# Packed tile numbers, a gated edge loop in pairs, and node stages written out

## The edit

- Tile numbers: four six-bit numbers are packed into one word in the setup (`packs`). `Tiles` loads 16 words once in 64 steps, and takes each step's number out with a shift and a mask into a register of its own.
- Gated loop: two steps a turn. Edge features of even and odd steps lie on partitions 0 to 63 and 64 to 127, and so do the weights; the two edge matmuls are cut into 256 columns and alternate between the halves. The rings hold 8 steps in place of 4, and each engine's order is set for a pair.
- Node stages are written out tile by tile (`every_step`, or a loop over `t`). ScalarE does part of the scaling by `rstd` with a `shift` of -mean times rstd; projection 1's copy to `xn` is on GpSimd; projection 2's norm, gain and offset take two instructions in place of three.
- The residual `2 * xn + be2`, made at the start of `last_nodes` before, is made on GpSimd during attention loop 2. The last scaling is shared by VectorE and ScalarE.

```diff
+class Tiles:
+
+
+    def __init__(self, eng, name, packs):
+        self.eng, self.name, self.packs = eng, name, packs
+        self.regs = [eng.alloc_register(f"{name}{i}") for i in range(2 * CH)]
+        self.known = {}
+        self.group = -1
+
+    def of(self, s):
+        if s not in self.known:
+            count = len(self.regs)
+            g = s // PACKED
+            if g // count != self.group:
+                self.group = g // count
+                self.eng.load(self.regs, self.packs[0:1, self.group * count:(self.group + 1) * count])
+            out = self.eng.alloc_register(f"{self.name}at{s}")
+            at = s % PACKED
+            src = self.regs[g % count]
+            if at:
+                self.eng.reg_alu(out, src, BITS * at, ALU.logical_shift_right)
+                src = out
+            if at < PACKED - 1:
+                self.eng.reg_alu(out, src, (1 << BITS) - 1, ALU.bitwise_and)
+            self.known[s] = self.eng.snap(out, min_val=0, max_val=NT - 1)
...
+                four = k["tile_i"][:].rearrange("one (g t) -> one g t", t=PACKED)
+                link(nc.vector.tensor_copy(k["packs"][:], four[:, :, PACKED - 1]))
+                for t in reversed(range(PACKED - 1)):
+                    link(nc.vector.scalar_tensor_tensor(k["packs"][:], k["packs"][:], float(1 << BITS), four[:, :, t],
+                                                        ALU.mult, ALU.add))
...
-    RING = 4
+    RING = 8
     with ExitStack() as scope:
         xw = sb("g_xw", [P, RING, 2 * D], F32, scope)
-        eat = sb("g_eat", [P, RING, P], F32, scope)
+        eat = sb("g_eat", [P, RING // 2, P], F32, scope)
...
-        hot = sb("g_hot", [P, 2, P], F32, scope)
+        hot = sb("g_hot", [P, 4, P], F32, scope)
...
+                    sp.dma_start(eat[half:half + DE, s % RING // 2], a["ea64t"][:, bass.ds(rows.of(s), P)]
+                                 ).then_inc(ea_in[s % RING], 16)
...
-                def body(i):
-                    if i.live:
-                        pe.wait_ge(ea_in[i.slot(RING)], i.turns(RING) * 16)
-                        if i.back(2).live:
-                            pe.wait_ge(z_made, i.back(2).done)
-                        nc.tensor.matmul(edge_ps[:, i.slot(2)], eat[:, i.slot(RING)], k["wee"][:],
-                                         start=True, stop=True).then_inc(edge_made, 1)
-                    j = i.back(1)
-                    if j.live:
-                        pe.wait_ge(z_made, j.done)
-                        if j.back(2).live:
-                            pe.wait_ge(relu_made, j.back(2).done)
-                        for c in range(2):
-                            cols = slice(c * P, (c + 1) * P)
-                            last = nc.tensor.transpose(hid_ps[:, j.slot(2), cols], z[:, j.slot(2), cols], k["ident"][:])
-                        last.then_inc(turned, 1)
-                    j = i.back(2)
-                    if j.live:
-                        pe.wait_ge(relu_made, j.done)
-                        o = core_ps[:, j.slot(2), 0:D]
-                        for c in range(2):
-                            nc.tensor.matmul(o, rt[:, j.slot(2), c * P:(c + 1) * P], k["w2"][:, c], start=(c == 0), stop=False)
-                        nc.tensor.matmul(o, k["ones3"][:], k["b2s"][:], start=False, stop=True).then_inc(core_made, 1)
-                    j = i.back(3)
-                    if j.live:
-                        pe.wait_ge(msg_made, j.done)
-                        if j.back(2).live:
-                            pe.wait_ge(added, j.back(2).done)
-                        nc.tensor.matmul(sum_ps[:, j.slot(2), 0:D], hot[:, j.slot(2)], msg[:, j.slot(2)],
-                                         start=True, stop=True).then_inc(sum_made, 1)
-                every_step(body, U, STEPS, 3)
+                def edge_pair(s):
+                    for side in range(2):
+                        pe.wait_ge(ea_in[(s + side) % RING], (s // RING + 1) * 16)
+                    for c in range(2):
+                        cols = slice(c * D, (c + 1) * D)
+                        for side in range(2):
+                            rows = slice(side * DE, (side + 1) * DE)
+                            last = nc.tensor.matmul(edge_ps[:, side, cols], eat[rows, s % RING // 2], k["wee"][rows, cols],
+                                                    start=True, stop=True)
+                            if c == 1:
+                                last.then_inc(edge_made, 1)
+
+                def turn(s):
+                    pe.wait_ge(z_made, s + 1)
+                    for c in range(2):
+                        cols = slice(c * P, (c + 1) * P)
+                        last = nc.tensor.transpose(hid_ps[:, s % 2, cols], z[:, s % 2, cols], k["ident"][:])
+                    last.then_inc(turned, 1)
+
+                def core(s):
+                    pe.wait_ge(relu_made, s + 1)
+                    o = core_ps[:, s % 2, 0:D]
+                    for c in range(2):
+                        nc.tensor.matmul(o, rt[:, s % 2, c * P:(c + 1) * P], k["w2"][:, c], start=(c == 0), stop=False)
+                    nc.tensor.matmul(o, k["ones3"][:], k["b2s"][:], start=False, stop=True).then_inc(core_made, 1)
+
+                def total(s):
+                    pe.wait_ge(msg_made, s + 1)
+                    if s >= 2:
+                        pe.wait_ge(added, s - 1)
+                    nc.tensor.matmul(sum_ps[:, s % 2, 0:D], hot[:, s % 4], msg[:, s % 2], start=True, stop=True).then_inc(sum_made, 1)
+
+                for s in range(0, STEPS + 4, 2):
+                    if s < STEPS:
+                        edge_pair(s)
+                    if 2 <= s < STEPS + 2:
+                        core(s - 2)
+                    if 4 <= s:
+                        total(s - 3)
+                    if 2 <= s < STEPS + 2:
+                        core(s - 1)
+                        total(s - 2)
+                    if s < STEPS:
+                        turn(s)
+                        turn(s + 1)
...
+                for s in range(STEPS + 1):
+                    if s < STEPS:
+                        act.wait_ge(z_made, s + 1)
+                        nc.scalar.activation(gate[:, s % 4], z[:, s % 2, D:], ACT.Sigmoid).then_inc(gate_made, 1)
+                    if s % 2:
+                        for j in (s - 1, s):
+                            act.wait_ge(turned, j + 1)
+                            nc.scalar.activation(rt[:, j % 2], hid_ps[:, j % 2, 0:2 * P], ACT.Relu).then_inc(relu_made, 1)
...
+                def make_z(s):
+                    dve.wait_ge(edge_made, s + 1)
+                    dve.wait_ge(xw_in[s % RING], (s // RING + 1) * 16)
+                    if s >= 2:
+                        dve.wait_ge(gate_made, s - 1)
+                    nc.vector.tensor_tensor(z[:, s % 2], edge_ps[:, s % 2], xw[:, s % RING], ALU.add).then_inc(z_made, 1)
+
+                def message(s):
+                    nc.vector.tensor_scalar(hot[:, s % 4], k["node_row"][:], k["dl"][:, s:s + 1], None, ALU.is_equal)
+                    dve.wait_ge(core_made, s + 1)
+                    dve.wait_ge(gate_made, s + 1)
+                    nc.vector.tensor_tensor(msg[:, s % 2], core_ps[:, s % 2, 0:D], gate[:, s % 4], ALU.mult).then_inc(msg_made, 1)
+
+                def add(s):
+                    dve.wait_ge(sum_made, s + 1)
+                    if s:
+                        dve.wait_ge(added, s)
+                    row = tile_of(k["acc"], tiles.of(s), D)
+                    nc.vector.tensor_tensor(row, row, sum_ps[:, s % 2, 0:D], ALU.add).then_inc(added, 1)
+
+                for s in range(0, STEPS + 4, 2):
+                    if s >= 4:
+                        add(s - 4)
+                    if s < STEPS:
+                        make_z(s)
+                    if 2 <= s < STEPS + 2:
+                        message(s - 2)
+                    if s < STEPS:
+                        make_z(s + 1)
+                    if s >= 4:
+                        add(s - 3)
+                    if 2 <= s < STEPS + 2:
+                        message(s - 1)
...
+    def scalar(self, act):
+        nc, k, y = self.nc, self.k, self.y
+        act.wait_ge(self.known, 1)
+        for t in range(NT):
+            if t >= 4:
+                act.wait_ge(self.shifted, t - 3)
+            nc.scalar.activation(y[:, t % 4], k["acc"][:, t, 0:D], ACT.Identity, scale=k["rstd"][:, t:t + 1],
+                                 bias=k["shift"][:, t:t + 1]).then_inc(self.normed, 1)
+
+    def pool(self, pool):
+        nc, y = self.nc, self.y
+        for t in range(NT):
+            pool.wait_ge(self.normed, t + 1)
+            nc.gpsimd.tensor_tensor(y[:, t % 4], y[:, t % 4], self.gain[:], ALU.mult).then_inc(self.scaled, 1)
+
     def vector(self, dve):
         nc, k, y = self.nc, self.k, self.y
-
...
-        def body(i):
-            if i.live:
-                if i.back(4).live:
```

(123 more changed lines are left out.)

135 lines of the change are left out of this document (38 added, 97 removed).

## The program it belongs to

```
# layer 0, gated
ei  = concat(x[src], edge_attr_64)                  # 256 + 64
msg = sigmoid(ei @ Wg + bg) * (relu(ei @ W1 + b1) @ W2 + b2)
x   = norm(x + norm(segment_sum(msg, dst) + x) * gamma + beta)
# layer 1, twice GATv2 (4 heads of 128, then one head of 256)
m     = xl[src] + xr[dst] + edge_attr_4 @ We        # xl = x @ Wl, xr = x @ Wr
alpha = segment_softmax(sum(leaky_relu(m) * att), dst)
h     = segment_sum(alpha * xl[src], dst) + bias    # then norm * g + be, elu after the first
x     = norm(x + h + x)
```

## The kernel as it stood

| | us |
|---|---|
| median of 3 runs (lowest, highest) | 4018.4 (4017.45, 4022.43) |
| the profiled execution: time, span | 4019.61, 4017.4 |
| busy PE, DVE, ACT, POOL in the whole span | 3438.6, 3177.0, 2110.4, 2110.6 |
| gated edge loop | about 164 to 1200 |
| gated_nodes and projection 1 | about 1200 to 1375 |
| attention loop 1 | about 1375 to 2800 |
| attended_nodes | about 2800 to 2885 |
| projection 2 | about 2890 to 3015 |
| attention loop 2 | about 3015 to 3925 |
| last_nodes | about 3925 to 4018 |
| second-turn `acc` scaling L1399 at 3927.94, one record (others of it 0.46) | 14.10 |
| one head of attention loop 2, step to step, DVE L1320 from 3506.49 to 3515.61, five steps | 9.12 |
| DVE in a step of the gated loop: L671, L679, L682, L686 (mean, one) | 0.692, 0.411, 0.286, 0.423 |
| DVE in gated_nodes, from one L728 to the next tile's (1224.34 after 1223.27, start of L733) | 1.07 |
| POOL in gated_nodes, L749 (mean, one) | 0.836 |

### Its profile

The page is one execution under the profiler, slowest core; times in us unless marked ns, Lnnn a source line. Parts: engine busy times, 40 slices in busy tenths (PEclk is TensorE's granted clock), DMA queues, the critical chain, the costliest instruction groups (busy, mean ns, idle before and its releaser), DMA issues. The chain is left out here.

```text
span 4017.4 us, 91814 instructions
## 1 busy us (share of the span) xinstructions
PE 3438.6 (86%) x25032; PEld 2874.1 (72%) x25032; DVE 3177.0 (79%) x10861; ACT 2110.4 (53%) x8696; POOL 2110.6 (53%) x1927
## 2 busy tenths in 40 slices
PE   5499999999995699999999999999177999999990
PEld 2266666666662398999999999998056888888880
DVE  4566666666667698899889888888777888888887
ACT  0133333333332387888888887887334555555550
POOL 0533333333333487777777777774465444444443
PEclk8699999999997899999999999999598999999995
DMA  5544444444431488777888787775202333333331
GB/s 191 149 119 120 121 119 121 119 120 120 119 102 58 124 171 168 160 161 159 159 161 160 158 160 156 159 159 98 78 21 63 102 100 103 105 106 105 103 95 36
DMA packets 273064, 492.89 MB, mean 123 GB/s; under 512 B 73038, under 2 KB 123050, under 8 KB 272592
## 3 DMA queue, kind: packets, MB, share of 16 engines
q0 software_dynamic: 147008, 383.36, 41.9%
q1 hardware_dynamic: 114854, 90.80, 7.6%
q10 hardware_dynamic: 10730, 13.14, 1.0%
HBM read 455.09 MB, written 32.04 MB: 121 GB/s over the span
## 5 line engine op out<-in xcount | busy, mean ns | idle before, releaser
L1192 POOL DMA_INDIRECT t_xl<-d_xl,idx x832 | 804.2, 967 | 657.5 <-PE banks L1246 506.7
L1246 PE MATMUL banks<-t_xl,t_exps_t 128*128 128x128 f32 (+1 forms) x4160 | 740.4, 309 | 143.9 <-ACT t_exps_t L1279 143.5
L1273 ACT ACTIVATE t_exps<-banks,t_low 128x128 f32<-128x128 f32 x2080 | 729.0, 361 | 0.2
L610 POOL DMA_INDIRECT g_xw<-d_xw,idx x416 | 393.2, 945 | 635.1 <-DVE g_z L671 631.1
L1216 PE MATMUL banks<-t_leaky,att_col 128*128 128x128 f32 x4992 | 717.0, 280 | 0.0
L1199 POOL DMA_INDIRECT t_xl<-d_xr,idx x416 | 643.5, 1547 | 128.7 <-issue 125.7
L1216 PEld LDWEIGHTS banks<-t_leaky,att_col 128*128 128x128 f32 x4992 | 658.0, 191 | 20.4
L1308 DVE SCALAR_TENSOR_TENSOR acc<-acc,t_fade,banks 128x128 f32 (+1 forms) x2080 | 661.9, 367 | 1.3 <-issue 0.6
L1246 PEld LDWEIGHTS banks<-t_xl,t_exps_t 128*128 128x128 f32 x4160 | 530.1, 192 | 174.3 <-ACT t_exps_t L1279 169.0
L1265 ACT ACTIVATE t_slope<-banks 128x512 f32<-128x512 f32 (+1 forms) x832 | 410.2, 493 | 407.3 <-PE banks L1236 405.8
L1230 PE MATMUL banks<-ident,t_xl 128*128 128x128 f32 x2496 | 559.9, 278 | 34.6 <-DMA t_xl<-d_xr,idx 21.6
(11 more groups left out here) (191 smaller groups left out, 5820.3 us busy)
## 6 DMA issues: line engine op xcount, KB each, us to landing
t_dlb<-d_dl SPq DMA_DIRECT2D x104, 256.0 KB, 3.3
g_eat<-in_ea64t SPq DMA_DIRECT2D x416, 32.0 KB, 2.4
t_xl<-d_xl,idx POOLq DMA_INDIRECT x832, 4.2
t_ea<-d_ea SPq DMA_DIRECT2D x208, 36.0 KB
d_xw<-s_xws SPq DMA_DIRECT2D x26, 256.0 KB, 2.2
g_xw<-d_xw,idx POOLq DMA_INDIRECT x416
d_xl<-p_xls SPq DMA_DIRECT2D x26, 256.0 KB, 2.0
d_xr<-p_xr SPq DMA_DIRECT2D x26, 256.0 KB, 2.2
```

What stands on the lines that cost most here:

```text
L1192: nc.gpsimd.indirect_dma_start(out=xl[:, i.slot(RING)], out_offset=None, in_=k[f"d_xl{layer}"], in_offset=at).then_inc(xl_in[i.slot(RING)] ...
L1246: last = nc.tensor.matmul(sum_ps[:, j.slot(2), cols], exps_t[:, j.slot(2), h * P:(h + 1) * P], xl[:, j.slot(RING), cols], start=True, stop ...
L1273: last = nc.scalar.activation(exps[:, j.slot(2), cols], wide_ps[:, j.slot(2), cols], ACT.Exp, bias=low[:, j.slot(2), h:h + 1], accum_out=s ...
```

## Forecast, written ahead of the run

The edge loops were taken to set most of the time, each by its own engine pair. Savings of 112 + 70 + 85 + 49 - 5 = 311 us gave 3708 us, 8 in 10 within 3600 to 3850.

## Timing with the edit

The edit saved 3.7% of the run time.

The changed kernel takes 3868.38 us (median of 4 runs, 3866.95 to 3870.8) against 4018.03 us before: a ratio of 0.9626, 95% interval 0.9609 to 0.9643. That is 150 us less; 311 were forecast.

The account below looks back on a forecast made before the run.

Parts of the forecast that it names:

- the edge matmul of the gated loop on two halves of the array: Gated loop: half-width matmuls on different array halves overlap, saving 0.27 us a step, 112 us over 416 steps.
- five record slots for the pair: Gated loop: a pair's eight half-width records of 0.21 us fill five slots in place of eight, 0.64 us less.
- 0.1 us a pair: Gated loop: allowance for TensorE going between whole and half array, a cost no row showed.
- what the packed tile numbers give in the attention loops: Attention loops: rarer tile-number loads, with a shift and mask each step, give back 70 us in the first, 85 in the second.
- The second loop's 910 us: Attention loop 2: 2.19 us a step over 416 steps against 1.82 undisturbed; 85 of 150 us counted back.
- the 16-word load: Attention loops: 16 registers loaded once in 64 steps replace 52 eight-number loads that were said to make 86 us.
- The residual in the second loop: Attention loop 2: the residual's 52 GpSimd instructions may disturb VectorE, 5 us lost.
- Node stages: Stages outside the edge loops: scaling, normalizing loops, second projection, other loop entries and last store together save 49 us.
- the entry of the hardware loop: Head of the last stage: the 14.1 us scaling, taken as a loop's entry, goes, saving 13 us.
- The two normalizing loops: Node stages: longest work a tile changes from VectorE's 1.07 us to GpSimd's 0.84, saving 12 us together.
- a share of 10: Node stages: other loop entries and the last store, estimated together at 10 us saved.
- Projection 2: Second projection: one 0.69 us instruction less for each of 26 tiles, VectorE busy 102 of 135 us; 14 us saved.

## Review

### Why the prediction was right or wrong

The direction was right; the size was not: 3708 us forecast, 3868 measured, outside the range.

**Main cause of the gain: the edge matmul of the gated loop on two halves of the array.** It was forecast at 112 us and gave 93 (1035.5 to 942.3 us). The mechanism holds. With both matmuls put on the same 64 rows the kernel took 4049 us, 181 more; with the matmul over the whole array in the same paired schedule it took 3964 us, 96 more. TensorE is busy for 1034.8 of the loop's 1035.5 us before, so what it saves is the loop's. Two terms were off and partly cancelled: I counted five record slots for the pair, and the halves overlap fully, four slots; I allowed 0.1 us a pair for the change between whole and half array, and it costs about 0.41 (0.19 at the two edges around the matmuls, 0.22 among them). The Trainium skill (TensorEngine Tiling (Array Packing), Key Properties) says that tiles work in parallel and that a change of mode drains the engine; the overlap of 1.70 to 0.85 us agrees, and the 0.41 us fit a drain, though no run shows that it is one.

**The step that failed: what the packed tile numbers give in the attention loops.** I forecast 70 us back in the first loop and 85 in the second; 14 and -2 came. Three things were wrong in it.

- The shift and the mask were named and not priced. They stand behind the last wait of the chain from VectorE's `t_fade` to ScalarE's exponentials, and in a step of 3.17 us before, VectorE is busy 3.03, ScalarE 2.77, and TensorE's records leave no gap, so a delay in the chain lengthens the step. The ordinary step went from 3.17 to 3.28 us and from 1.82 to 1.90: 46 and 29 us over the loops, which ate most of what the rarer loads saved. With the same instructions, loads included, placed ahead of the waits the kernel took 3751.7 us, 117 us less, and the steps were 3.17 and 1.82 again. Of these 117 us 75 are the ordinary steps', from the shifts and masks; about 24 more are the loads' in the first loop. With the numbers loaded unpacked, eight a time, it took 3901 us. So the packing as written is worth 33 us, and the placement of its instructions costs 117. The forecast 155 us was nearly there to be had (12 + 117 = 129, with the residual's cost of 24, forecast apart, still in it), only not by this order of instructions.
- The second loop's 910 us began at a wrong mark. Projection 2 ends at 3066 us, not 3015; the loop lasts 850 us, and 416 undisturbed steps take 757, so that 93 us were in question and not 150. The count of instructions in the window would have shown it: the stretch I used holds 363 of projection 2's 520 matmul records.
- I forecast the 16-word load as nearly free, being rare. It costs 3 to 5 us each time in loop 1, about 24 us.

**The residual in the second loop** was forecast at 5 us lost. Leaving its 52 GpSimd instructions out gave 24 us. GpSimd has idle time there (busy 431 of 852 us), but of VectorE's small instructions with all inputs in SBUF those that overlap its own get slower (`t_low` 159 to 523 ns; 276 in the mean of all), and they lie on the chain.

**Node stages** were forecast at 49 us and gave 45 (6.4 + 24.8 - 10.3 + 24.4, less 0.2), by other parts than forecast: that the sum is close is luck. These parts are read from the two traces; no run undid them.

- last_nodes: 24.4. The 14.1 us instruction is gone, the normalizing loop went from 29 to 25 us, and the scaling with the last stores from 24 to 17. I had put the 14.1 us to the entry of the hardware loop and forecast 13 us for it. The size came true, but the trace of before speaks for another cause:

```profile
3927.57 14.19 POOL L1382 TENSOR_TENSOR xn<-xn,ln_offset 128x6656 f32<-128x6656 f32 x1 [18.93 <-ACT xn L1373]
3927.61 0.42 DVE L1404 BATCH_NORM_STATS2 st<-acc  x1
3927.94 14.10 DVE L1399 SCALAR_TENSOR_TENSOR acc<-acc,rden,ln_bias 128x256 f32 x1
```

  GpSimd's addition of the residual's offset runs from 3927.57 to 3941.76. VectorE's `bn_stats`, with one input in SBUF, takes its usual 0.42 us beside it. The scaling, with two, begins next and ends 0.28 us after GpSimd, at 3942.04. In the changed kernel this GpSimd instruction stands in the second loop, cut in 26. So moving the residual probably took about 14 us out of last_nodes and put 24 into the loop; no run leaves the hardware loop and moves the residual alone.
- The two normalizing loops: 12 us forecast; about 4 came in last_nodes and at most the 6.4 of gated_nodes. I took GpSimd's product at 0.84 us; beside VectorE's two-input add it takes 0.90, so a tile takes 0.87 in place of 1.07.
- Projection 1: 24.8, of which I had nothing but a share of 10. ScalarE now makes the next tile's scaled rows ahead, and TensorE no longer waits up to 1.8 us for VectorE's: a tile takes 3.65 us in place of 4.04 and 5.72 by turns, about 4.9 in the mean.
- Projection 2: 14 us gain forecast (one instruction of 0.69 us less on each of 26 tiles, which alone would be 18), 10 us lost. I took the busiest engine for the limit. A tile took about 6.25 us before, with no engine busy above 5.1 of it: a chain of engines waiting for each other sets it. GpSimd is on that chain, and its instructions got longer. The groups of POOL in projection 2, before and then after:

```profile
L1018 POOL TENSOR_SCALAR p_yb<-p_ya 128x512 f32<-128x512 f32 x26 | 43.3, 1666 | 15.9 <-DVE p_ya L1061 15.9
L1036 POOL TENSOR_TENSOR xr_parts<-p_left,xr_parts 128x256 f32 (+1 forms) x26 | 17.8, 687 | 0.0
```
```profile
L1056 POOL TENSOR_SCALAR p_yb<-p_ya 128x512 f32<-128x512 f32 x26 | 48.4, 1860 | 15.0 <-DVE p_ya L1089 15.0
L1074 POOL TENSOR_TENSOR xr_parts<-p_left,xr_parts 128x256 bf16<-128x256 f32 x26 | 27.0, 1042 | 0.0
```

The last row takes 1042 ns where it took 687, and the first 1860 where it took 1666. The last one runs beside the first of VectorE's affine instructions, which has two inputs in SBUF where the one in its place had one. A tile takes 6.85 us. That the two inputs are the cause was not tested by a run.

The sum of the parts is 93 + 14 - 2 + 45 = 150 us.

### What to carry to other kernels

Where several engines are within a few tenths of a microsecond of the step, ask of every added register instruction which wait it stands behind: moving the same loads, shifts and masks ahead of the waits was worth 117 us of 3868, more than the packing (33). When one instruction is far longer than others of its line, look at what the other engines run in that time before giving it a cause. A matmul that fills half the array's rows can share the array with its neighbour, but price the way into half-array form and back (0.41 us here) and gather several matmuls for one such visit. Before a stage's time is set against a step's, cut the trace at the stage's own instructions and check their count.

### What the runs showed of the hardware that was not expected

- The overlap of the two halves does not hang on alternating order. With both matmuls of one half ahead of both of the other, the pair's eight records still took 1.07 us (805.50 to 806.57). The two records that signal the end of a step's edge matmuls, the fourth and the eighth in the program, are the last two to start in all 208 pairs, within 0.05 us of each other. So the second half's first three records start ahead of the first half's last, and each half works through its own records.
- GpSimd work in its idle time is not free for VectorE: 52 instructions of 0.6 to 0.8 us, 36 us of GpSimd time, cost the loop 24 us. Before the change one GpSimd instruction of 14.19 us stood beside a VectorE record of 14.10 us that elsewhere takes 0.46.
- Loading 16 words into registers delayed loop 1's chain by 3 to 5 us, and eight words by 1.6 us, when they stood behind waits; ahead of the waits the loads all but vanish from the steps.
